# First chunk's layer norms on VectorE by Newton steps, and activation tables loaded by one-column calls

### Which function is being tuned?

```python
x = x + layernorm(attn(layernorm(x), w_qkv, b_qkv, w_proj, b_proj))
x = x + layernorm(ffn(layernorm(x), gate_w, w1, w2, w3, sw1, sw2, sw3, expert_bias))

def layernorm(x, eps=1e-5):
    return (x - mean(x)) / sqrt(var(x) + eps)

# attn: softmax(q k / 32 + slope * distance, causal) v, then w_proj and b_proj
# ffn:  scores = sigmoid(x gate_w); two best of scores + bias; routed and shared
#       (silu(x w1) * (x w3)) w2, added up for each row
```

### What does the change do?

In step 7 ScalarE no longer takes roots. VectorE computes the reciprocal square root of chunk 0's variances itself, `inverse_root`: a first guess from the bits of the number (a shift, then a multiplication and addition on integers), and three Newton steps of three operations each, eleven linked operations in place of one reciprocal. The semaphore `c_own` takes the place of `c_var` for chunk 0. The six roots of chunks 1 to 3 and the final norms stay on ScalarE. Besides, ScalarE makes five calls on one column whose result is not used, `table_of`: one of the exponential after stage A's last output, and four of the sigmoid, each behind a silu of stage C. Two small tiles are added, 20 bytes in each partition. The first cast of ScalarE also waits for GpSimd's first memset, whose tile the new calls read.

```diff
--- before.py
+++ after.py
@@ -163,7 +163,9 @@
 
 PROJ_AT = [2, 3, 4, 5]
 WEIGHT_TURNS = {3: (0, 0, 2, 1), 4: (2, 1, 2, 1), 5: (2, 1, 2, 1), 6: (2, 1, 2, 1), 7: (2, 1, 0, 0)}
-ROOTS_AT = [14, 20]
+HALF_EXPONENT = 0x5f3759df
+NEWTON = 3
+SIGMOID_AFTER = [(0, 0), (1, 0), (2, 0), (2, 2)]
 
 
 def group_of(v):
@@ -204,7 +206,7 @@
         ("rank", 3), ("count",), ("pos", 3), ("table",), ("xs", 3, 0), ("hid", 3, 1), ("xs", 3, 1),
         ("hid", 3, 2), ("experts",)]
 SEATED = [u for u in PLAN if u[0] in ("tr", "proj", "gate", "logits", "hid", "rank", "count")]
-ROOTS = [(0, 0), (0, 1)] + [u[1:] for u in PLAN if u[0] == "root"]
+ROOTS = [u[1:] for u in PLAN if u[0] == "root"]
 SEATS = 4
 RING = 4
 G_PARTS = ((slice(0, P), slice(0, MT - 1)), (slice(0, MROWS[-1]), slice(MT - 1, MT)))
@@ -277,6 +279,8 @@
         empty = place(ctx, "empty", [P, 1, D], BF16)
         pos_b = place(ctx, "pos_b", [P, 16], F32)
         slp = place(ctx, "slp", [P, GROUPS, 4], F32)
+        half_c = place(ctx, "half_c", [P, TT], F32)
+        unused = place(ctx, "unused", [P, 1], F32)
         key_bias = [place(ctx, f"key_bias{n}", [P, 4, 8], F32) for n in range(2)]
         rowmax = place(ctx, "rowmax", [P, 4, QT], F32)
         shift = place(ctx, "shift", [P, 4, QT], F32)
@@ -497,6 +501,7 @@
         c_proj = sem("c_proj")
         c_chain = sem("c_chain")
         c_var = sem("c_var")
+        c_own = sem("c_own")
         c_std = sem("c_std")
         c_y1 = sem("c_y1")
         c_x1 = sem("c_x1")
@@ -969,6 +974,11 @@
                     act.copy(xT_hi_a[:, d, :], ps[:, d, :]).then_inc(a_xhi, 1)
 
 
+            def table_of(function):
+
+                act.activation(unused[:, :], ones_b[:, 0:1], function)
+
+            act.wait_ge(ones_set, 1)
             act.wait_ge(ident_loaded, 16)
             act.copy(identb[:, :], ident[:, :]).then_inc(consts_b, 1)
             root_a(0)
@@ -995,6 +1005,7 @@
             with act.Fori(0, CHUNKS - 1) as c:
                 act_a(c, False)
             act_a(CHUNKS - 1, True)
+            table_of(ACT.Exp)
 
 
             def exps(it, v):
@@ -1032,8 +1043,6 @@
 
             def act_step(it):
                 for v in range(NS):
-                    if it == STEPS - 1 and v in ROOTS_AT:
-                        root(ROOTS_AT.index(v) + 1)
                     exps(it, v)
                     if v == 1 and it:
                         copy_out(it - 1, 3)
@@ -1061,6 +1070,8 @@
                     prev = ("hid", (t - 2) // MT, (t - 2) % MT)
                     act.wait_ge(c_free[slot(prev)], freed(prev))
                 act.activation(silu[0:r, t % 2, :], ps[0:r, bank(u), :], ACT.Silu).then_inc(c_silu, 1)
+                if (c, m) in SIGMOID_AFTER:
+                    table_of(ACT.Sigmoid)
                 act.wait_ge(c_free[slot(u)], freed(u))
                 if c:
                     act.wait_ge(g_out, 16 * 4 * c)
@@ -1163,6 +1174,7 @@
         def _(dve):
             ca = Chain(a_chain, A_CHAIN)
             cc = Chain(c_chain, None)
+            n_own = [0]
 
             def norm_a(c):
                 ca.turn(c)
@@ -1303,17 +1315,36 @@
                 dve.tensor_tensor(s13_lo[:, k, :, :], s13_raw[k][:, :, :], s13_hi[:, k, :, :],
                                   ALU.subtract).then_inc(c_slo, 1)
 
-            def gathered():
+            def gathered(c):
 
                 wait_alone(dve, c_chain, cc.count)
                 for t in range(TT):
                     last = dve.bn_aggr(mv_c[:, t, :], st_c[:, t, :])
                 cc.link(dve, last)
-                dve.tensor_scalar(var_c[:, :], mv_c[:, :, 1], EPS, None, ALU.add).then_inc(c_var, 1)
-
-            def inverted(n):
-                dve.wait_ge(c_std, n)
+                dve.tensor_scalar(var_c[:, :], mv_c[:, :, 1], EPS, None, ALU.add
+                                  ).then_inc(c_own if c == 0 else c_var, 1)
+
+            def inverted(c, n):
+                if c == 0:
+                    inverse_root()
+                    return
+                dve.wait_ge(c_std, root_of(c, n))
                 cc.link(dve, dve.reciprocal(rstd_c[:, :], std_c[:, :]))
+
+            def inverse_root():
+
+                wait_alone(dve, c_own, n_own[0] + 1)
+                n_own[0] += 1
+                cc.link(dve, dve.tensor_scalar(half_c[:, :].bitcast(I32), var_c[:, :].bitcast(I32), 1, None,
+                                               ALU.logical_shift_right))
+                cc.link(dve, dve.tensor_scalar(rstd_c[:, :].bitcast(I32), half_c[:, :].bitcast(I32), -1,
+                                               HALF_EXPONENT, ALU.mult, ALU.add))
+                for _ in range(NEWTON):
+                    cc.link(dve, dve.tensor_tensor(half_c[:, :], rstd_c[:, :], rstd_c[:, :], ALU.mult))
+                    cc.link(dve, dve.scalar_tensor_tensor(out=half_c[:, :], in0=half_c[:, :], scalar=-0.5,
+                                                          in1=var_c[:, :], op0=ALU.mult, op1=ALU.mult))
+                    cc.link(dve, dve.scalar_tensor_tensor(out=rstd_c[:, :], in0=half_c[:, :], scalar=1.5,
+                                                          in1=rstd_c[:, :], op0=ALU.add, op1=ALU.mult))
 
             def normed(t, dst, src):
                 return dve.tensor_scalar(dst, src, mv_c[:, t, 0:1], rstd_c[:, t:t + 1],
@@ -1338,9 +1369,9 @@
 
                 y = y_c[c % 3]
                 if n in (0, 4):
-                    gathered()
+                    gathered(c)
                 elif n == 1:
-                    inverted(root_of(c, 0))
+                    inverted(c, 0)
                     for t in range(TT):
                         last = normed(t, y[:, t, :], y[:, t, :])
                     last.then_inc(c_y1, 1)
@@ -1356,7 +1387,7 @@
                         last = dve.bn_stats(st_c[:, t, :], x_c[:, t, :])
                     cc.post(last)
                 else:
-                    inverted(root_of(c, 1))
+                    inverted(c, 1)
                     for t in range(TT):
                         last = normed(t, y[:, t, :], x_c[:, t, :])
                     last.then_inc(c_xn, 1)
```

### What did one profiled run look like?

How to read it: one execution, slowest core, us unless ns; L and a number is a source line. 1 busy time by engine, 2 the same in 40 slices (tenths; PEclk the granted TensorE clock), 3 DMA queues, 4 the chain that set the end, 5 groups by cost and what they waited for, 6 DMA issues and landing times. The chain is left out here.

```text
span 853.0 us, 13900 instructions
## 1 busy us (share of the span) xinstructions
PE 767.2 (90%) x4660; PEld 490.4 (57%) x4674; DVE 476.9 (56%) x1161; ACT 380.3 (45%) x714; POOL 243.0 (28%) x203
## 2 busy tenths in 40 slices
PE   3999999989999999999899998969696859999975
PEld 3878777745555555555454443646454647777643
DVE  5634447866666666666565135565646516644076
ACT  5211211045666666666566554524455525434111
POOL 6000032353324343435331011142523430000571
PEclk9999999979999999999899999989899879999978
DMA  9644775560446878789851422445421338994274
GB/s 319 242 160 172 259 246 188 180 154 14 101 103 134 157 152 170 146 162 243 168 118 42 143 74 72 161 148 157 157 94 72 115 80 211 279 233 114 88 245 185
DMA packets 108257, 133.44 MB, mean 156 GB/s; under 512 B 51296, under 2 KB 70368, under 8 KB 107168
## 3 DMA queue, kind: packets, MB, share of 16 engines
q1 hardware_dynamic: 86208, 106.84, 44.1%
q0 software_dynamic: 15728, 19.73, 11.0%
q10 hardware_dynamic: 6256, 6.03, 2.3%
HBM read 84.53 MB, written 50.59 MB: 158 GB/s over the span
## 5 line engine op out<-in xcount | busy, mean ns | idle before, releaser
L1207 DVE CUSTOM_DVE_ANT_0 ps<-ps,alibi 128x1024 f32<-128x1024 f32 (+7 forms) x256 | 191.8, 776 | 108.9 <-PE ps L1615 81.8
L1011 ACT ACTIVATE probs<-ps,key_bias 128x512 f32<-128x512 f32 (+3 forms) x384 | 193.6, 584 | 130.5 <-PE ps L1691 89.7
L857 POOL TENSOR_SCALAR alibi<-rel_b,slp 128x1024 f32<-128x1024 f32 x32 | 91.1, 2847 | 255.6 <-DVE rowmax L1207 169.9
L1707 PE MATMUL ps<-probs,ones 128*32 128x512 f32 (+3 forms) x768 | 147.1, 504 | 0.0
L1707 PE MATMUL ps<-probs,v_st 128*32 128x512 f32 (+3 forms) x672 | 127.8, 501 | 0.2 <-ACT raw L1031 0.2
L1615 PE MATMUL ps<-k_st,q_st 96*128 96x512 f32 (+3 forms) x288 | 98.8, 397 | 5.0 <-DVE rowmax L1207 4.3
L1684 PE MATMUL ps<-q_st,k_st 98*128 98x512 f32 (+3 forms) x288 | 79.6, 363 | 4.8 <-ACT probs L1011 4.2
L1615 PEld LDWEIGHTS ps<-k_st,q_st 96*128 96x128 f32 x288 | 47.6, 190 | 52.5 <-DVE rowmax L1207 34.4
L1825 PE MATMUL ps<-xsT,w13r 128*128 128x256 bf16 (+1 forms) x552 | 68.1, 280 | 9.8 <-DMA xsT<-rows_by_expert 9.6
L1825 PEld LDWEIGHTS ps<-xsT,w13r 128*128 (+1 forms) x552 | 58.0, 108 | 22.5 <-issue 12.1
L1707 PEld LDWEIGHTS ps<-probs,v_st 128*32 128x32 f32 x672 | 34.1, 110 | 58.9 <-issue 26.7
(11 more groups left out here) (186 smaller groups left out, 1306.9 us busy)
## 6 DMA issues: line engine op xcount, KB each, us to landing
qk_split<-qk_out SPq DMA_DIRECT2D x32, 512.0 KB, 3.3
q_st<-qk_split SPq DMA_DIRECT2D x36, 256.0 KB, 4.3
k_st<-qk_split SPq DMA_DIRECT2D x36, 256.0 KB, 6.5
results_by_tile<-ro ACTq DMA_DIRECT2D x23, 256.0 KB, 4.0
w13r<-in_w POOLq DMA_DIRECT2D x16, 352.0 KB, 8.2
x_a<-in_x SPq DMA_DIRECT2D x4, 1024.0 KB, 5.7
v_rows<-v_out SPq DMA_DIRECT2D x16, 256.0 KB, 2.0
attended<-raw SPq DMA_DIRECT2D x16, 256.0 KB, 4.6
```

The source lines that it names most:

```text
L857: pool.tensor_scalar(alibi[h % 2][:, :], rel_b[:, :], slp[:, it % GROUPS, h:h + 1], None, ALU.mult).then_inc(b_alibi, 1)
L1011: act.activation(probs[:, v % 4, e, 0:width], ps[:, score_bank(v, e), 0:width], ACT.Exp, bias=key_bias[it % 2][:, 2 * pair + e, j - 4 * qc ...
L1207: dve.tensor_tensor_reduce(scores, scores, alibi[h % 2][:, S - width:S], 1.0, -3e38, ALU.add, ALU.max, rowmax[:, h, i:i + 1]).then_inc(b_m ...
L1707: last = pe.matmul(ps[row:row + HD, VALUE_BANK, q0 - CH * qc:CH], lhsT, probs[:, v % 4, e, 0:width], start=j == 0, stop=j == 4 * qc + 3, t ...
```

### How fast was the old version?

| what | value |
|---|---|
| median of 3 runs | 854.21 us (853.3 to 856.48) |
| the profiled execution's own time | 855.27 us |
| span of its trace | 853.0 us |
| busy share of the span: PE, PEld, DVE, ACT, POOL | 90%, 57%, 56%, 45%, 28% |
| mean granted TensorE clock | 0.959 |

### Faster or slower?

Change in run time: -0.69%.

The changed kernel took **848.8 us** (median of 9 runs, 844.81 to 851.35) against 854.21 us for the kernel before (9 runs beside them). The ratio is 0.9931, with a 95% interval of 0.991 to 0.9953: 5.9 us faster by the ratio, with 4.0 to 7.7 in the interval. The prediction was 847.9 us, 845.9 to 851.0. A second measurement on another chip gave 848.35 us against 854.04, 0.9932 [0.9903, 0.9961]. The profiled execution's own time is 848.8 us, its span 846.5 us, against 853.0 before.

A forecast was written before the change was run, and what follows sets the result against it. It took TensorE's waits in step 7 for exponentials, delayed by ScalarE's roots and table loads, as the loss: 1.66 + 4.62 = 6.28 us off 854.21 gives 847.9 us, other parts taken as 0; range 845.9 to 851.0.

The forecast's parts named there:

- The two stalls: Step 7: TensorE loses 1.66 and 4.62 us to ScalarE's two roots and their loads; 6.28 us comes back.
- The clock's part of the second: Behind the second stall of step 7, a low TensorE clock, mean 0.68, costs about 1.28 of the 4.62 us.
- Eleven operations at 0.22: VectorE's linked root operations in both norms: 22 x 0.22 = 4.84 us added, against 6.09 us removed.
- Rival 4: Linked VectorE operations cost 0.80 us each everywhere, sums' reciprocal 6.4 us later: up to 860.6 us; chance 0.05.
- Rival 3: Newton operations on VectorE are held by GpSimd's multiplication, up to 2.49 us: 850.3 us; chance 0.05.
- VectorE is just in time.: VectorE finishes norms and split at about 523.1 us; step 7's sums land for 523.15, so the margin is small.
- the turning point of 0.51 us an operation: VectorE's linked root operations turn the change from gain to loss where one costs more than 0.51 us.
- I take no cost: Start of stage C: GpSimd's chunk 1 multiplication ends at 519.58 us, before TensorE's last values at 519.98; cost 0.
- rival 2: The reciprocals' transfer for chunk 1 becomes the bound, up to 2.4 us late: 850.3 us; chance 0.07.
- The tables, 0 and 0: Exponential's load before step 0 and four sigmoid loads in stage C fall into idle time; 0 taken for each.
- Rival 1: TensorE's clock stays low for a while at the handover from stage B to C: 849.2 us; chance 0.11.
- rival 5: Something else just behind holds step 7's exponentials, TensorE's loss stays: 854.2 us; chance 0.04.

The follow-up runs named there:

- B: The kernel before the change, with chunk 0's two roots on ScalarE in step 7; 854.21 us.
- 45 exponentials: C with 45 one-column exponentials on ScalarE ahead of unit 20 of step 7; 852.24 us against 854.04, ratio 0.9979.
- all roots: C with first and second roots of chunks 1 to 3 on VectorE too, first-norm normed rows moved ahead of the hidden tile's product; 834.07 us, 0.9791.
- C: The changed kernel: B with chunk 0's roots on VectorE and the five table calls; 848.8 us against 854.21, ratio 0.9931.
- order-alone kernel: C with the first-norm normed rows of chunks 1 to 3 moved ahead of the hidden tile's product, their roots left on ScalarE; 847.53 us, 0.9905.
- split later: The kernel with first roots, with the split of the shared weights moved behind the reciprocal of step 7's sums; 833.17 us against 853.53, 0.977.
- only the roots: C without any table call, chunk 0's roots still on VectorE; 846.68 us against 854.24, ratio 0.9909.
- first roots: C with the first roots of chunks 1 to 3 on VectorE too, normed rows moved ahead of the hidden tile's product; 831.77 us against 852.86, 0.9771.
- tables-only kernel: B with the exponential and sigmoid table calls alone, chunk 0's roots left on ScalarE; 854.82 us against 854.24, ratio 0.9997.
- loads alone: C with the root's table called ahead of units 14 and 20 of step 7, no root computed; 851.92 us against 854.24, 0.9973.

### Why was the prediction right?

**The two stalls, 1.66 + 4.62 = 6.28 us.** Right in place and size: the border fell by 2.08 - 0.44 = 1.64, the second by 11.19 - 6.45 = 4.74, and step 7 as a whole by 6.56; the 0.18 that the two don't hold lies behind the first border, where the distance between the copies around the first pair of loads fell from 6.94 to 5.13, by 1.81. Comparing step 7 with the end of step 6 was the right template; the predicted 6.57 us from the scores to the last value product were 6.45.

**The clock's part of the second, 1.28.** Right in size: 1.31 by the same work at either clock, B's against that with 45 exponentials, where ScalarE was away for 4.20 us and the loss was 3.00 and not 4.72. But the low clock behind such a pause came in some executions and not in others, so that part of the gain is one of an average, and how often B has it is not known.

**Eleven operations at 0.22.** 0.20, and 2.3 us for a chain. Rival 4 (0.80 everywhere) is out. Rival 3's hold exists, as the kernel with all roots shows with 1.2 to 1.3 us an operation; in C neither chain met a multiplication, since these began at 506.70 and 514.57 and the chains ended at 503.11 and 514.42, the second by 0.15 us. The Trainium skill, page "SBUF — State Buffer", section "Who interferes with whom", says that a VectorE instruction with two SBUF inputs contends with a GpSimd instruction that reads SBUF and that the loser blocks for the whole instruction; the 1.28 us beside 2.52 / 2 agree with that. It also says that issue order decides who blocks; here the multiplication began 0.6 us behind the addition both in the order-alone kernel (addition 4.69) and in the one with the split later (addition 2.49), so there the starts of whole groups do not tell. In step 7 they do, the multiplication being held only where it began 1.42 us or more behind the normed rows. How the two engines take turns within such groups remains open.

**"VectorE is just in time."** The time was right (free at 521.37; the predicted 523.1 is 521.6 when counted from the start of step 7, which came 1.46 us earlier in this execution), in part by luck. The working left the rows beside GpSimd's multiplications as they were, and they moved: in B the first normed rows took 3.84 us, the variance 0.80 and the second normed rows 2.36; in C these took 1.92, 0.17 and 3.84, and the addition between them 3.59 in place of 2.50. Either way it is some 3.0 us above the lengths that these rows have alone. In C's second profile VectorE was free 1.05 us earlier against the transfer. The consequence was not right. I let every microsecond of VectorE be one of the kernel, and priced rivals 3 and 4 and the turning point of 0.51 us an operation by that. Nine Newton steps made the sums' reciprocal 6.3 us late and the first silu of stage C only 0.04 us. What the step left out is VectorE's idle time behind that reciprocal, 4.41 us in C, and more of it before the rows that TensorE waits for. The forecast didn't hang on it; the rivals' prices did, and were too high.

**GpSimd's multiplication, "I take no cost".** Mis-sized at times. I had half a microsecond of margin and looked at the transfer it waits for, as rival 2; it is the multiplication itself that is stretched, from 2.99 to 5.91 us, when VectorE's split holds it up instead of its holding VectorE. Of the six profiled executions with C's step 7 and its split in place (C twice, only the roots, first roots, all roots, order alone) one showed it, and lost 3.56 us.

**The tables, 0 and 0.** Right: 0.9997 for the calls alone, and 0.99 us of cover left where 0.95 was predicted.

**The sum.** Predicted 6.28 us, measured 5.4 by the medians and 5.9 by the ratio, with 6.56 in step 7. The profile's 6.50 us of span agree with the prediction by deviations that cancel: C is 1.46 us earlier at the third-last copy (step 5's 1.82, less 0.36 elsewhere), gains 6.56 in step 7, and takes 1.52 us longer from the last copy to the end, 1.27 of it in stage C. The change does not touch step 5. That the 1.52 is scatter alone is not shown; the prediction had named time lost behind the first projection as a sign against it. What speaks for scatter is that the calls alone, which are all that the change does there, gave a ratio of 0.9997 [0.9975, 1.0019], and that stage C took 123.3 to 125.8 us in kernels with C's code there. The interval of the ratio, 4.0 to 7.7 us, contains 6.56. Whether the kernel as a whole gains less than step 7 does is not settled: the late multiplication in some executions would take something (one in six at 3.56 is 0.6 us), and the scatter of step 5 hides it. Rival 1 (the clock stays low) and rival 5 (no effect) are out by the windows and step 7 of both profiles.

### What carries over to other kernels?

Price a stall against the same place without it, elsewhere in the same trace: step 6's end gave the gain of step 7 within 0.3 us. An engine that is busy until its next input arrives has not thereby become the bound: look at its idle time behind that input, and at who waits for what it makes, before you call its margin zero. And where VectorE and GpSimd work side by side, a change of order or of a few microseconds moves the rows that hold each other; the largest gain found here, 2.3%, came with the first roots of chunks 1 to 3 on VectorE and the normed rows moved out from beside a multiplication into idle time, and for chunk 0 it also needed GpSimd, not VectorE, to be the engine that was held.

### What did the runs show of the hardware that I had not expected?

- A pause of TensorE of the same length at the same place had a low clock behind it in one execution and not in others: 1.58 or 1.59 us before the scores of step 7, followed by a mean of 0.68 over 4 us with only the second root moved, and by 1.00 in B, in the tables-only kernel and in the one with the loads alone.
- The same pair of GpSimd multiplications took 2.5 to 3.0 us or 5.4 to 5.9 us, and the normed rows of VectorE beside them 2.9 to 3.9 or 1.9: one of the two engines is held. Which one differed between executions of the same code, and went with the start of the multiplication, up to 1.24 us behind the normed rows or from 1.42 on.
- One-column exponentials of ScalarE in a row took 0.10 us each (45 in 4.32 us), where a single one between other work showed 0.20.
- Linked VectorE operations on four columns, 0.16 us each, took 1.21 to 1.28 us beside GpSimd's multiplication and the subtraction behind it, four in a row and not once.
